# Reading two score banks with one exponential in the attention of a fused layer

**Profiler page.** How to read it: one execution, slowest core, us unless ns; L and a number is a source line. 1 busy time by engine, 2 the same in 40 slices (tenths; PEclk the granted TensorE clock), 3 DMA queues, 4 the chain that set the end, 5 groups by cost and what they waited for, 6 DMA issues and landing times.

```text
span 1725.2 us, 17963 instructions; the slowest of 8 cores (1719.4 to 1725.2 us)
## 1 busy us (share of the span) xinstructions
PE 1357.1 (79%) x5152; PEld 485.4 (28%) x5152; DVE 604.5 (35%) x1174; ACT 645.3 (37%) x1170; POOL 0.2 (0%) x4
## 2 busy tenths in 40 slices
PE   0135688587588587588588588889999999989998
PEld 0112222222222222222221222124444444444443
DVE  2436532633632633632632633321122222222332
ACT  1432254254254254254254255543333333330111
POOL 0000000000000000000000000000000000000000
PEclk9998855855855855855855855559999999999999
DMA  3220000000000000000000000001222222215443
GB/s 82 87 96 31 31 1 13 25 1 13 25 1 13 25 1 13 25 1 13 25 1 13 25 1 1 1 25 61 86 84 76 74 74 84 76 63 182 171 171 122
DMA packets 19074, 82.26 MB, mean 48 GB/s; under 512 B 2914, under 2 KB 3492, under 8 KB 15780
## 3 DMA queue, kind: packets, MB, share of 16 engines
q1 hardware_dynamic: 18980, 81.11, 14.3%
HBM read 72.72 MB, written 8.39 MB: 47 GB/s over the span
## 4 chain that ended last, share of the span: by engine, by line
PE 71%; DVE 19%; issue 5%; ACT 3%; DMA 1%; DVEq 1%; SPq 0%; ACTq 0%
PE SA L850 10%; PE PG L678 7%; PE PD L684 7%; PE SA L652 6%; PE PA L506 6%; PE PB L506 5%; PE SA L913 5%; PE PA L850 5%; PE PB L850 5%; PE SA L733 3%; PE SA L737 3%; PE PA L913 3%; PE PB L913 2%; PE SA L791 2%; DVE arena L749 1%
## 5 line engine op out<-in xcount | busy, mean ns | idle before, releaser
L663 ACT ACTIVATE arena<-SA 128x512 bf16<-128x512 f32 (+1 forms) x320 | 170.5, 533 | 252.5 <-PE PB L658 99.1
L678 PE MATMUL PG<-arena 128*33 128x512 bf16 (+1 forms) x320 | 174.1, 544 | 77.1 <-DVE arena L673 50.9
L652 PE MATMUL SA<-arena 32*128 32x512 bf16 (+1 forms) x320 | 165.7, 521 | 60.0 <-ACT arena L573 40.8
L684 PE MATMUL PD<-arena 128*33 128x512 bf16 (+1 forms) x320 | 176.0, 558 | 4.8 <-DVE arena L726 4.6
L850 PE MATMUL SA<-xnT,wbuf_b 128*128 128x512 bf16 x768 | 173.6, 379 | 0.0
L506 PE MATMUL PA<-xnT,arena 128*128 128x512 bf16 x384 | 103.6, 418 | 52.0 <-DVE arena L499 52.0
L670 DVE TENSOR_TENSOR arena<-arena,mask_b 128x128 bf16<-128x128 bf16 x128 | 28.5, 223 | 283.4 <-ACT arena L663 281.7
L652 PEld LDWEIGHTS SA<-arena 32*128 32x128 bf16 x320 | 31.2, 98 | 271.7 <-issue 271.6
L850 PEld LDWEIGHTS SA<-xnT,wbuf_b 128*128 128x128 bf16 x768 | 75.2, 98 | 90.6
L549 ACT ACTIVATE arena<-PA,blat_f 128x512 f32<-128x512 f32 x16 | 11.0, 687 | 239.2 <-PE PA L537 239.0
L461 PE MATMUL PT<-ident_b,rtmp 128*128 128x128 bf16 x128 | 16.2, 307 | 106.2 <-DVE rtmp L457 106.2
(11 more groups left out here) (126 smaller groups left out, 1644.6 us busy)
## 6 DMA issues: line engine op xcount, KB each, us to landing
arena<-wqkv SPq DMA_DIRECT2D x24, 512.0 KB, 4.6
wbuf_i<-wg SPq DMA_DIRECT2D x24, 512.0 KB, 4.0
arena<-wu SPq DMA_DIRECT2D x24, 512.0 KB, 3.8
arena<-wd SPq DMA_DIRECT2D x8, 1536.0 KB, 12.5
arena<-x SPq DMA_DIRECT2D x16, 512.0 KB, 4.0
xnT<-xT SPq DMA_DIRECT2D x8, 1024.0 KB, 9.3
out<-xnT SPq DMA_DIRECT2D x8, 1024.0 KB, 4.7
arena<-wcproj SPq DMA_DIRECT2D x8, 512.0 KB, 3.9
```

Of the source, the lines that this page charges most:

```text
L652: E("tensor", lambda e, i=i, qoff=qoff, N=N, p=p, SAp=SAp: e.matmul(SAp[:, 0:N], aug_k[p][0:32, i * 128:(i + 1) * 128], aug_q[p][0:32, qof ...
L663: E("scalar", lambda e, N=N, ip=ip, SAp=SAp: e.activation(pt_A[ip][:, 0:N], SAp[:, 0:N], AF.Exp, scale=SCL), reads=[rSAp], writes=[rpa], i ...
L678: E("tensor", lambda e: e.matmul(PG[0:33, qoff - 512 * j:qoff - 512 * j + N], aug_v[p][:, i * 66:i * 66 + 33], pt_A[ip][:, 0:N], start=(i ...
L684: E("tensor", lambda e: e.matmul(PD[0:33, qoff - 512 * j:qoff - 512 * j + N], aug_v[p][:, i * 66 + 33:(i + 1) * 66], pt_B[ip][:, 0:N], sta ...
```

**Timings so far.**

| what | value |
| --- | --- |
| median of 3 runs | 1777.07 us (1729.63 to 1816.45) |
| the profiled execution's own time | 1726.75 us |
| its span, slowest core | 1725.2 us |
| PE busy / ACT busy / DVE busy | 1357.1 / 645.3 / 604.5 us |
| mean granted TensorE clock of that core | 0.781 |
| the same, 590 to 700 us (one group's attention) | 0.59 |
| the same, 1230 to 1710 us (network) | 1.00 |
| exponentials of head A, L663 | 320, 533 ns each, 170.5 us |
| value matmuls of head A, L678 | 320, 544 ns each, 174.1 us |
| mask multiplication, L670 | 128, 223 ns each |

**Task.**

```python
xn = _layernorm(x, axis=-1)
# attention: per head, q, k, v of 64 reduced to 32
q_lat = q @ q2l_w.T + q2l_b              # k_lat, v_lat alike, with kv2l_w
q_lat = q_lat * cos + _rotate_half(q_lat) * sin      # k_lat alike
q_for_k = q_lat @ wqk_w.T + wqk_b
att = einsum('bhql,bhkl->bhqk', q_for_k, k_lat) * 32 ** (-0.5)
att = softmax(where(causal, att, -inf))
y_lat = einsum('bhqk,bhkl->bhql', att, v_lat)
s = (y_lat @ l2o_w.T + l2o_b).reshape(B, T, C) @ cproj_w.T + cproj_b
# network
g = silu((silu(xn @ wg.T) * (xn @ wu.T)) @ wd.T)
x = x + s * g
```

**Change tried.** The banks of one head lie side by side: SA01 holds SA0 and SA1, SB01 holds SBo and PB. The scores of an even key tile go to the first half and those of the odd tile to the second. After the odd tile one exponential per head reads 512 + N columns (N is the odd tile's width), from both banks, into one of two double-width buffers. The masks follow both. The value matmuls come three tiles after the scores in place of two. Four matmuls at the start write each of the four banks once. The output projection uses two banks in turn, each read right after its matmuls, in place of four banks that are read after all matmuls.

```diff
-        pt_A = [carve(512) for _ in range(3)]
-        pt_B = [carve(512) for _ in range(3)]
+        ptA_pair = [carve(1024) for _ in range(2)]
+        ptB_pair = [carve(1024) for _ in range(2)]
...
+        SA01 = es.enter_context(nc.psum_tensor("SA01", [128, 1024], F32))[:]
+        SB01 = es.enter_context(nc.psum_tensor("SB01", [128, 1024], F32))[:]
+        SA0 = SA01[:, 0:512]
+        SA1 = SA01[:, 512:1024]
+        SBo = SB01[:, 0:512]
+        PB = SB01[:, 512:1024]
...
+        for _bk, _rbk in ((SA0, rSA0), (SA1, rSA1), (SBo, rSBo), (PB, rPB)):
+            E("tensor", lambda e, _bk=_bk: e.matmul(
+                _bk, onesA_f[:], cos_f[0:1, 0:512], start=True, stop=True,
+                skip_group_check=True),
+              reads=[res("onesA"), res("cos")], writes=[_rbk], inc="pe")
...
-                    ip = i % 3
-                    rpa, rpb = res("pt_A%d" % ip), res("pt_B%d" % ip)
-                    SAp, rSAp = (SA0, rSA0) if i % 2 == 0 else (SA1, rSA1)
+                    pp = (i // 2) % 2
+                    off = (i % 2) * 512
+                    rpa, rpb = res("pt_A%d" % pp), res("pt_B%d" % pp)
...
-                    E("scalar", lambda e, N=N, ip=ip, SAp=SAp: e.activation(
-                        pt_A[ip][:, 0:N], SAp[:, 0:N], AF.Exp, scale=SCL),
-                      reads=[rSAp], writes=[rpa], inc="sc")
-                    E("scalar", lambda e, N=N, ip=ip, SBp=SBp: e.activation(
-                        pt_B[ip][:, 0:N], SBp[:, 0:N], AF.Exp, scale=SCL),
-                      reads=[rSBp], writes=[rpb], inc="sc")
...
+                    if i % 2 == 1:
+                        NE = 512 + N
+                        E("scalar", lambda e, NE=NE, pp=pp: e.activation(
+                            ptA_pair[pp][:, 0:NE], SA01[:, 0:NE], AF.Exp,
+                            scale=SCL),
+                          reads=[rSA0, rSA1], writes=[rpa], inc="sc")
+                        E("scalar", lambda e, NE=NE, pp=pp: e.activation(
+                            ptB_pair[pp][:, 0:NE], SB01[:, 0:NE], AF.Exp,
+                            scale=SCL),
+                          reads=[rSBo, rPB], writes=[rpb], inc="sc")
+                        for ii in (i - 1, i):
+                            if max(512 * j, 128 * ii) == 128 * ii:
+                                o2 = (ii % 2) * 512
...
-                    if i >= 2:
-                        avq[i - 2]()
-                if ni >= 2:
-                    avq[ni - 2]()
-                avq[ni - 1]()
+                    if i >= 3:
+                        avq[i - 3]()
+                for q_ in range(max(0, ni - 3), ni):
+                    avq[q_]()
...
-            cbank = ((PA, rPA), (PB, rPB), (SA0, rSA0), (SA1, rSA1))
             for ch in range(4):
-                ps, rps = cbank[ch]
+                ps, rps = (PA, rPA) if ch % 2 == 0 else (PB, rPB)
```

More of the change, by code:

```diff
@@ L353, in build_nc @@
         PA = es.enter_context(nc.psum_tensor("PA", [128, 512], F32))[:]
-        PB = es.enter_context(nc.psum_tensor("PB", [128, 512], F32))[:]
         PD = es.enter_context(nc.psum_tensor("PD", [128, 512], F32))[:]
-        SA0 = es.enter_context(nc.psum_tensor("SA0", [128, 512], F32))[:]
-        SA1 = es.enter_context(nc.psum_tensor("SA1", [128, 512], F32))[:]
-        SBo = es.enter_context(nc.psum_tensor("SBo", [128, 512], F32))[:]
+        SA01 = es.enter_context(nc.psum_tensor("SA01", [128, 1024], F32))[:]
[4 more added lines that the diff above has]
+        PB = SB01[:, 512:1024]
         PG = es.enter_context(nc.psum_tensor("PG", [128, 512], F32))[:]
@@ L648, in emit_pass3 @@
                     N = 512 * j + 512 - qoff
-                    ip = i % 3
-                    rpa, rpb = res("pt_A%d" % ip), res("pt_B%d" % ip)
-                    SAp, rSAp = (SA0, rSA0) if i % 2 == 0 else (SA1, rSA1)
-                    E("tensor", lambda e, i=i, qoff=qoff, N=N, p=p, SAp=SAp: e.matmul(
-                        SAp[:, 0:N], aug_k[p][0:32, i * 128:(i + 1) * 128],
+                    pp = (i // 2) % 2
+                    off = (i % 2) * 512
+                    rpa, rpb = res("pt_A%d" % pp), res("pt_B%d" % pp)
@@ L654, in emit_pass3 @@
+                    E("tensor", lambda e, i=i, qoff=qoff, N=N, p=p, off=off:
+                      e.matmul(
+                        SA01[:, off:off + N], aug_k[p][0:32, i * 128:(i + 1) * 128],
                         aug_q[p][0:32, qoff:qoff + N],
                         start=True, stop=True, skip_group_check=True),
[L656 to L659, removed]
+                      reads=[rak, raq],
+                      writes=[rSA0 if off == 0 else rSA1], inc="pe")
@@ L660, in emit_pass3 @@
+                    E("tensor", lambda e, i=i, qoff=qoff, N=N, p=p, off=off:
+                      e.matmul(
+                        SB01[:, off:off + N], aug_k[p][32:64, i * 128:(i + 1) * 128],
                         aug_q[p][32:64, qoff:qoff + N],
                         start=True, stop=True, skip_group_check=True),
-                      reads=[rak, raq], writes=[rSBp], inc="pe")
-                    E("scalar", lambda e, N=N, ip=ip, SAp=SAp: e.activation(
-                        pt_A[ip][:, 0:N], SAp[:, 0:N], AF.Exp, scale=SCL),
-                      reads=[rSAp], writes=[rpa], inc="sc")
@@ L676, in em_av @@
-                    def em_av(i=i, j=j, qoff=qoff, N=N, ip=ip, p=p,
+                      reads=[rak, raq],
+                      writes=[rSBo if off == 0 else rPB], inc="pe")
+                    if i % 2 == 1:
[11 more added lines that the diff above has]
+                                o2 = (ii % 2) * 512
+                                E("vector", lambda e, pp=pp, o2=o2: e.tensor_mul(
+                                    ptA_pair[pp][:, o2:o2 + 128],
+                                    ptA_pair[pp][:, o2:o2 + 128], mask01_b[:]),
+                                  reads=[res("mask01_b"), rpa], writes=[rpa],
+                                  inc="dv")
+                                E("vector", lambda e, pp=pp, o2=o2: e.tensor_mul(
+                                    ptB_pair[pp][:, o2:o2 + 128],
+                                    ptB_pair[pp][:, o2:o2 + 128], mask01_b[:]),
+                                  reads=[res("mask01_b"), rpb], writes=[rpb],
+                                  inc="dv")
@@ L677, in em_av @@
+                    def em_av(i=i, j=j, qoff=qoff, N=N, pp=pp, p=p, off=off,
                               rpa=rpa, rpb=rpb):
@@ L679, in em_av @@
                             PG[0:33, qoff - 512 * j:qoff - 512 * j + N],
-                            aug_v[p][:, i * 66:i * 66 + 33], pt_A[ip][:, 0:N],
+                            aug_v[p][:, i * 66:i * 66 + 33],
+                            ptA_pair[pp][:, off:off + N],
                             start=(i == 0), stop=(i == 4 * j + 3),
@@ L685, in em_av @@
                             PD[0:33, qoff - 512 * j:qoff - 512 * j + N],
-                            aug_v[p][:, i * 66 + 33:(i + 1) * 66], pt_B[ip][:, 0:N],
+                            aug_v[p][:, i * 66 + 33:(i + 1) * 66],
+                            ptB_pair[pp][:, off:off + N],
                             start=(i == 0), stop=(i == 4 * j + 3),
@@ L796, in build_nc @@
                       reads=[rwpb, ryT], writes=[rps], inc="pe")
-            for ch in range(4):
-                ps, rps = cbank[ch]
                 E("scalar", lambda e, ps=ps, ch=ch, dtile=dtile: e.activation(
```

**After the run.** New time over old: 1.0976, so slower.

The change made the kernel slower: 1905.58 us median against 1729.71 us, ratio 1.0976 with a 95% interval of 1.0921 to 1.1031. The ratio compares the means of the fast executions, 1898.2 and 1729.4 us; two slower ones of the kernel before, 1777.07 and 1816.45 us, are not in it. The profiled execution took 1905.43 us. Most of its cores ended near 1875 us and only two at 1904 us, so two things have to be told apart.

What follows compares the result with a forecast made beforehand. TensorE, at about half clock, was taken to set the attention loops' pace. Eight groups times 24 us (17 handovers, 7 tails) give 190 us; on 1726.75 us that makes about 1915 us, range 1850 to 1985 us.

Steps and rivals of the forecast that it cites:

- The step that the next scores must wait for both exponentials: Attention loops, between pairs: the next pair's scores wait for both wide exponentials, making a pair's cycle about 4.1 against 3.02 us.
- The last two: Terms of the pair's cycle: 0.43 us for the late second score matmul, 0.87 us for value matmuls queued ahead.
- The step that counted 16 handovers and four block ends (tails) in each group of two heads, 24 us a group: Attention blocks: 16 handovers at 1.05 us cost 17 us, four tails at 1.7 us more cost 7 us, per group.
- The step "nothing comes back elsewhere": Outside the attention loops: no time is regained, since the output projection's evictions are shorter than its eight matmuls.
- The clock, given as the strongest way to the other side: Attention: with more pauses TensorE might get full clock, halving score and value matmuls, for near 1750 us; no separate chance.

**Why the prediction was right, and where its sum was off.**

The forecast was 1915 us (1850 to 1985), slower, from a cycle of 4.1 us for a pair of key tiles in place of 3.02 us. The median is 1905.58 us, and the direction and the mechanism hold. The main cause is that one exponential over both banks of a head takes away the second bank that TensorE could fill meanwhile, and hands over two tiles at once. In most executions two or four cores ran the last stage, which the change leaves alone, at a granted clock of 0.81 and took 25 to 30 us longer; the figures here are of cores without this dip. With narrow exponentials put back alone, such cores took 1687 to 1703 us against 1873 to 1879 us; with the wide ones kept and a third double bank added, 1785 to 1789 us.

**The step that the next scores must wait for both exponentials.** Right. At the 128 handovers from one pair to the next, TensorE waits 65.8 + 46.4 = 112 us for them, and the scores of the two heads, which ran at the same time before, start 0.92 us apart. A full pair's cycle was put at 4.1 us and is 4.31 to 4.32 us. The terms were 0.75, 0.93 and 1.03 us on ScalarE, then 0.1, 0.43 and 0.87 us; the trace has 0.76, 0.93 and 1.02, then 0.14, 0.51 and 0.96 us. The last two were too small: matmul starts that were already in the rows of before, 0.54 and 0.97 us apart, should have been used. With narrow exponentials and only one score bank for each head the kernel also lost 75 to 95 us, so a missing second bank costs without any width. Width costs too: with a third double bank the wide exponentials still took 64 us more in the blocks than narrow ones.

**The step that counted 16 handovers and four block ends (tails) in each group of two heads, 24 us a group.** Too large. The four blocks of a group grew by -0.50, 2.71, 5.31 and 7.91 us, 15.4 us a group. The tail is 3.07 us against 1.60 us, 1.47 us more where 1.7 us was said. What was missed stands at a block's start: there TensorE already waited before (26.1 us in all) until VectorE had copied PG, because the value matmuls overwrite it. The start of such a block before (core 5) and after (core 7), first scores and first value matmul:

```profile
608.17 0.58 PE L652 MATMUL SA<-arena 32*128 32x512 bf16 x1 [0.41 <-DVE arena L742]
...
611.77 0.58 PE L678 MATMUL PG<-arena 128*33 128x512 bf16 x1 [1.06 <-DVE arena L724]
```

```profile
663.74 0.58 PE L660 MATMUL SA<-arena 32*128 32x512 bf16 x1 [0.41 <-DVE arena L763]
...
668.29 0.61 PE L698 MATMUL PG<-arena 128*33 128x512 bf16 x1
```

That is 3.60 us before, with three tiles' scores done, and 4.55 us after, with four tiles' scores and a handover done. So the first handover of a block is nearly free against the kernel before. With wide exponentials for full pairs alone the blocks took 100 us more than with narrow ones, where 12 handovers of 1.29 us in 8 groups give 124 us.

**The step "nothing comes back elsewhere".** Wrong. Value matmuls three tiles behind the scores, in place of two, let one more tile's scores run before the wait for that copy. With that lag and its deeper buffers alone the kernel took 1699.92 us, ratio 0.9825 to the kernel before. On core 0 of both, 28 us apart, the epilogue matmuls (the fp32 ones behind each block) took 92.9 us in place of 103.1 us: about 10 of the 28 us are the granted clock, which came back to full more often, and the rest lies in the blocks. The wide exponentials therefore cost about 180 us against a kernel that has the lag and narrow ones. The start-up matmuls and the projection on two banks were rightly put at nothing: ratio 0.9998.

**The clock, given as the strongest way to the other side.** It went the opposite way. The mean granted clock of the cores without the last stage's dip fell from 0.781 to 0.790 down to 0.746 to 0.748. Such a mean falls also because attention, the part at half clock, became longer; but it fell over the end of a block (8 us) from 0.70 to 0.50 as well; windows of one core before and one after:

```profile
666.00:674.00 8.00, 7.65 (x25) 2.11 (x23) 2.75 (x10) 3.28 (x9) 0.00 (x0) 0.70 0.01 2
```

```profile
1036.00:1044.00 8.00, 7.17 (x17) 2.34 (x17) 1.33 (x7) 1.53 (x3) 0.00 (x0) 0.50 0.00 0
```

The columns are the busy times of TensorE, weight load, VectorE, ScalarE and GpSimd, then the granted clock. Before, TensorE was busy without a break up to the epilogue and came back to 2.4 GHz for it in this block, as in 12 of 32. After, it pauses at the diagonal for 0.24 and 0.44 us (exponentials) and 0.45 us (a mask) and stays at 1.2 GHz, in all 32, so the epilogue matmuls take 127.3 us in place of 105.0 us. The sum had no term for these 22 us. With the exponentials narrow on the diagonal and wide elsewhere, they took 85.1 us, so it is the diagonal's wide exponentials that cost the clock. The two runs differ in the diagonal alone; that the pauses are what does it is read from the timelines, and the chip's rule was not tested.

**What made the total fit.** In sum on a core without the dip: blocks 683.2 - 555.5 = 128 us, epilogue matmuls 22 us, together 150 of the 153 us found. The forecast was 190 us, so the handovers and tails were oversized by 60 us against the blocks and a clock term of 22 us was missing. The median is nearer to the forecast only because two or four cores lost another 25 to 30 us in 8 of 11 executions, in the last stage, at a granted clock of 0.81; that part is luck. Without that the kernel took 1880 us, inside the range as well.

ScalarE did save something, only not where time was to be had: its busy time fell from 645.3 to 634.9 us, in 320 fewer instructions. The Trainium skill ("ScalarE: Activation LUTs", What ACT_TABLE_LOAD costs) gives 186 ns and 0.833 ns an element for an activation with immediate scale and bias, and says that ones issued back to back overlap by about 93 ns. The trace agrees: 1.02 us at 1024 wide less 0.60 us at 512 is 0.82 ns an element, which leaves a constant of 0.18 us, and narrow ones of 0.60 us started 0.50 us apart. So two narrow ones took about 1.09 us where the wide one takes 1.02 us, and merging could save little. The last diagonal pair of a block even reads more than before, 640 columns in place of 256 and 128.

**What to carry to other kernels.**

Before merging reads of two PSUM banks into one instruction, ask which engine would have filled one of the banks meanwhile; if that engine sets the pace, the merge puts read and write in turn, and here ScalarE's busy time fell by 10 us while the kernel lost about 153 us. A handover costs only where nothing else makes its engine wait, so count those that coincide with a wait of before as free. A longer lag between producer and consumer, which came along with this change, was the part worth keeping: alone, with its deeper buffers, it took 1699.92 us against 1729.63 us.

**What the runs showed of the hardware.**

Where TensorE is full and the clock is granted in full, 24 accumulating matmuls of 512 columns take 5.34 us on core 0 of the kernel after, and 6.48 us on core 7 in the same stage at a granted clock of 0.81, a level between the two that attention moves between. It held for about 160 us on two cores of a die, while the other two ran at 1.00, and in other executions, of this kernel or of one with a third double bank, on four or six cores. The Trainium skill ("TensorE: Matmul & The Clock Gate", Seeing it yourself) names a limit of 13/16, that is 0.8125, for dense matmuls on three cores of a die; the level agrees with the 0.81 here, but the page has it take a whole die, and here it took a pair of cores. That the speed of the epilogue changes with the exponentials at the end of the block ahead of it, 2.07 against 1.12 us for two small fp32 matmuls, was also not expected.
